# Graph message passing on one core: the vector products are added on VectorE, and GpSimd issues its gathers and scatters in pairs

## The chip, the cores and the metric

The kernel runs on one NeuronCore of a Trainium2 chip. The metric is device time in microseconds (us) for one execution; lower is better. Engine names in the rows: PE is TensorE, DVE is VectorE, ACT is ScalarE, POOL is GpSimd, SP is SyncE.

## The reference, cut to what matters

50,000 nodes with 160 features (64 scalars, 32 vectors of 3 components) and 50,000 edges sorted by `dst`.

```python
h = jnp.maximum(_layernorm(x, axis=-1), 0.0)
xs, xv = _split(h[dst], 64)            # gather, per edge
es, ev = _split(edge_attr_32, 8)
s1 = jnp.einsum('ea,eb,abc->ec',  xs, es, W1) * c1
s2 = jnp.einsum('eai,ebi,abc->ec', xv, ev, W2) * c2
v1 = jnp.einsum('ea,ebi,abc->eci', xs, ev, W3) * c3
v2 = jnp.einsum('eai,eb,abc->eci', xv, es, W4) * c4
tp = concat(s1 + s2, v1 + v2)          # scaled
agg = segment_sum(tp @ Wm + bm, src)   # scatter-add
out = x + h + concat(h, agg) @ Wu + bu
```

The change touches `s2`: it sums over the three components i, and the products of two components (i = 0 and i = 1) are added to each other before they meet the weight `W2`.

## The kernel before, in words

**Two stages.** First a pass over all nodes (layer norm, relu, node part of the output, transposed edge attributes), which writes `h_dram`, `et_dram` and the first part of `out`. Then the edge stage: 98 blocks (`NB`) of 512 edges, four groups of 128 edges each (`G = 4`). Block k uses slot q = k % 2 of every double buffer. Each engine has its own program with a loop over blocks, and semaphores tie them together; the order on each engine is the order in which its function `edge_block` is written.

**One block k, by engine.**

- GpSimd issues, for each group, an indirect DMA that gathers 128 rows of `h_dram` into `hg` for block k+2 (`gather`, L459), and one that scatter-adds 128 rows of `dd_s` into `out` for block k-2 (`scatter`, L469). Gathers of k+2 wait until PE has transposed block k out of the same slot (`s_aux`) and DVE has made the row numbers of block k-2 (`s_rows`). Scatters 0 and 2 of a block wait for ScalarE's copy of the messages (`s_mdc`) and until all earlier scatters have landed (`s_scat`). At the head of the block stand two additions (`add_products`, L488): products of component 1 into those of component 0, of block k-1.
- PE (L1012): transposes of the gathered rows of k+1 (`rows_to_columns`, L920), the contraction of block k-1 (`contract`), replication of the edge attributes for DVE's steps EV0 and EV1 of block k (`replicate`, L940), messages 0 and 1 of k-1, scalars of k+1, replication for EV2, messages 2 and 3 of k-1, replication for step ES of k+1. The last four matmuls of `contract` wait for the additions (`s_vsum`).
- DVE (L822): step ES (one product of 128x5120, L784), the counting of equal sources (`owners`, L804 to L813), then EV0, EV1, EV2, each two products of 128x1024 (L789, L791); `row_numbers` (L820) of block k-1 stands behind EV0. EV1 needs PE's replication, which waits for ES to be read; ES of block k+1 needs a replication that waits for EV1 of block k.
- ScalarE copies the transposed rows and the scalars out of PSUM, copies the contracted products (`copy_tp`, L627) and the messages (`copy_md`, L619).
- SP issues the loads of edge attributes and the replication of operands.

Of the kernel before, what the change touches and what calls it, by code (L numbers as in the profile page):

```python
# [7 lines left out]
ALU = mybir.AluOpType  # L8
# [13 lines left out]
G = 4  # L22
T = -(-N // (P * G)) * G
NB = T // G
# [21 lines left out]
STEPS = 4  # L46
ES, EV0, EV1, EV2 = range(STEPS)
# [37 lines left out]
def after(k, n):  # L85

    return not isinstance(k, int) or k >= n
# [18 lines left out]
def tp_message_passing(nc, x, src, dst, src_rows, e, w1, w2, w3, w4, wm, bm, wu, bu, out):  # L106
    ctx = ExitStack()
    with ctx:
# [301 lines left out]
        def _(pool):  # L410
# [22 lines left out]
            def wait(s, value):  # L433


                pool.wait_ge(s, value)
                pool.sem_inc(s_passed, 1)
# [20 lines left out]
            def gather(k, q, t):  # L458
                pool.indirect_dma_start(  # L459
                    out=hg[:, q, t, :], out_offset=None, in_=h_dram,  # L460
                    in_offset=bass.IndirectOffsetOnAxis(ap=dst_slot[:, q, t:t + 1], axis=0),
                ).then_inc(s_gath[q], 16)

            def scatter(k, q, t):
                if t in (0, 2):
                    wait(s_mdc, k * 4 + 3 + t // 2)
                    if after(k, 1) or t > 0:
                        wait(s_scat, k * (G * 16) + t * 16)
                pool.indirect_dma_start(  # L469
                    out=out, out_offset=bass.IndirectOffsetOnAxis(ap=row_slot[:, q, t:t + 1], axis=0),  # L470
                    in_=dd_s[:, q, t, :], in_offset=None, compute_op=ALU.add,
                ).then_inc(s_scat, 16)
# [7 lines left out]
            for q in range(RING2):  # L480
                pool.wait_ge(s_bst[q], 16 * (NB // RING))

            def add_products(k, q, h):

                if h == 0:
                    wait(s_prod, k * STEPS + EV1 + 1)
                to = prod[:, q, FIRST[EV0] + h, :]
                pool.tensor_tensor(to, to, prod[:, q, FIRST[EV1] + h, :], ALU.add).then_inc(s_vsum, 1)  # L488

            def edge_block(k, q, with_gather=True):  # L490

                if after(k, 1) and (with_gather or k <= NB):
                    for h in range(2):
                        add_products(k - 1, 1 - q, h)
                if with_gather:
                    wait(s_aux, k * AUX + V_ROWS + 1)
                    wait(s_dslot, k + 3)
                if after(k, 2):
                    wait(s_rows, k - 1)
                for t in range(G):  # L500
                    if with_gather:
                        gather(k + 2, q, t)
                    if after(k, 2):
                        scatter(k - 2, q, t)

            for k in range(4):
                edge_block(k, k % 2)
# [166 lines left out]
        def _(dve):  # L674
# [93 lines left out]
            def products(k, q, c, u):  # L768
                dve.wait_ge(s_rep, k * STEPS + u + 1)
                if u == ES:  # L770
                    dve.wait_ge(s_oper_s[q], (c + 1) * (4 * len(S_BY_DMA) * 16))
                    dve.wait_ge(s_oper_v[q], (c + 1) * (4 * len(V_BY_DMA) * 16))
                    dve.wait_ge(s_auxc, k * COPIES + XV1)
                    dve.wait_ge(s_mslot, k + 1)
                    if after(k, 2):
                        dve.wait_ge(s_contr, k - 1)
                if u == EV0:
                    dve.wait_ge(s_auxc, k * COPIES + Y3_B)
                banks = pair_of(u)
                op = operand[:, q]  # L780
                f = FIRST[u]
                if u == ES:
                    shape = [P, 2, 5, W]
                    last = v.tensor_tensor(prod[:, q, f:f + 10, :].rearrange("p (j n) w -> p j n w", j=2),  # L784
                                           op[:, None, XS:XS + 5, :].to_broadcast(shape),
                                           banks[:, :, None, :].to_broadcast(shape), ALU.mult)
                else:
                    i3 = EV.index(u)
                    v.tensor_tensor(prod[:, q, f:f + 2, :], op[:, XV + i3:XV + i3 + 1, :].to_broadcast([P, 2, W]),  # L789
                                    banks, ALU.mult)  # L790
                    last = v.tensor_tensor(prod[:, q, f + 2:f + 4, :], op[:, Y3:Y3 + 2, :], banks, ALU.mult)  # L791
                last.then_inc(s_prod, 1)

            def owners(k, q, c):


                dve.wait_ge(s_srl[q], (c + 1) * 16)
                dve.wait_ge(s_mslot, k + 1)
                if after(k, 2):
                    dve.wait_ge(s_md, (k - 2) * 4 + 4)  # L800
                for t in range(G):
                    odd = t % 2
                    hits = same[:, q, t // 2, odd:2 * odd + 1, :].rearrange("p a b -> p (a b)")
                    last = v.scalar_tensor_tensor(out=hits, in0=src_rep[:, q, P * (t - odd):P * (t + 1)],  # L804
                                                  scalar=srcf_slot[:, q, 0, t:t + 1],
                                                  in1=upto[:, 1 - odd:2, :].rearrange("p a b -> p (a b)"),
                                                  op0=ALU.is_equal, op1=ALU.mult, accum_out=count[:, t:t + 1])
                last.then_inc(s_count, 1)
                dve.wait_ge(s_count, k + 1)
                v.scalar_tensor_tensor(out=shift[:, :], in0=count[:, :], scalar=1.5, in1=srcf_slot[:, q, 1, :],  # L810
                                       op0=ALU.is_gt, op1=ALU.mult).then_inc(s_shift, 1)
                dve.wait_ge(s_shift, k + 1)
                v.tensor_tensor(row_f[:, q, :], shift[:, :], srcf_slot[:, q, 0, :], ALU.add).then_inc(s_same, 1)  # L813
# [8 lines left out]
            def edge_block(k, q, c):  # L822
                products(k, q, c, ES)
                owners(k, q, c)
                products(k, q, c, EV0)
                if after(k, 1):
                    row_numbers(k - 1, 1 - q)
                products(k, q, c, EV1)
                products(k, q, c, EV2)

            def split_bias():

# [22 lines left out]
        def _(pe):  # L855
# [93 lines left out]
            def contract(k, q, final=False):  # L949

                def to_s(half, w, x, start=False, stop=False):
                    for c in range(2):
                        r = mm(tp_s[half][c], w[:, V0 * c:V0 * (c + 1)], x, start=start, stop=stop)  # L953
                    return r

                pe.wait_ge(s_prod, k * STEPS + ES + 1)
                if final:
                    pe.wait_ge(s_tp, k * 2)
                else:
                    pe.wait_ge(s_auxc, (k + 1) * COPIES + Y3_B)  # L960
                e = prod[:, q, FIRST[ES]:FIRST[ES] + 10, :].rearrange("p (j n) w -> p j n w", j=2)
                y = [prod[:, q, FIRST[EV[i3]] + 2:FIRST[EV[i3]] + 4, :] for i3 in range(3)]
                d = [prod[:, q, FIRST[EV[i3]]:FIRST[EV[i3]] + 2, :] for i3 in range(3)]

                to_s(0, w1c[:, 0, 0, :], e[:, 0, 0, :], start=True)
                for i3 in range(2):
                    mm(tp_v[i3], w4c[:, 0, :], e[:, 0, 2 + i3, :], start=True, stop=False)
                to_s(0, w1c[:, 0, 1, :], e[:, 0, 1, :])
                for i3 in range(2):
                    mm(tp_v[i3], w4c[:, 1, :], e[:, 1, 2 + i3, :], start=False, stop=False)  # L970
                for j in range(2):
                    mm(tp_v2[j], w4c[:, j, :], e[:, j, 4, :], start=True, stop=False)
                to_s(1, w1c[:, 1, 0, :], e[:, 1, 0, :], start=True)
                to_s(0, w1c[:, 1, 1, :], e[:, 1, 1, :])
                pe.wait_ge(s_prod, k * STEPS + EV2 + 1)
                for i3 in range(2):
                    mm(tp_v[i3], sum_b[:, :], y[i3][:, 0, :], start=False, stop=False)
                for j in range(2):
                    mm(tp_v2[j], sum_b[:, :], y[2][:, j, :], start=False, stop=True)
                to_s(1, w2c[:, 0, :], d[2][:, 0, :])  # L980
                to_s(0, w2c[:, 1, :], d[2][:, 1, :])
                for i3 in range(2):
                    mm(tp_v[i3], sum_b[:, :], y[i3][:, 1, :], start=False, stop=True)
                pe.wait_ge(s_vsum, (k + 1) * 2)
                to_s(0, w2c[:, 0, :], d[0][:, 0, :], stop=True)
                to_s(1, w2c[:, 1, :], d[0][:, 1, :], stop=True).then_inc(s_contr, 1)

# [98 lines left out]
```

## Time and profile before

| | |
|---|---|
| median of 3 runs | 2072.17 us (2070.93 to 2072.47) |
| profiled execution, its own time | 2071.15 us |
| its span | 2069.4 us (1.75 us lie around it) |
| mean granted TensorE clock | 0.958 |
| first ES of the edge stage | 406.33 us |
| last ES of the edge stage | 2026.29 us |

The span is the time from the first to the last instruction of the profiled execution. The edge stage sets most of it: 98 ES instructions lie between 406.33 and 2026.29 us. Times in rows are us from the start of the span, unless marked ns. An engine's "idle before" a group is what it waited just before those instructions, with the engine, line or DMA whose end released it; "issue" means that nothing visible was waited for.

### The profile page before, as it was taken

The page shows a single profiled execution, that of the slowest core. Times are in us where ns is not written, and L with a number is a line of the kernel's source. Part 1 is how long each engine was busy: PE and PEld are TensorE (multiplying, and loading weights), DVE is VectorE, ACT ScalarE, POOL GpSimd, SP SyncE. Part 2 cuts the span into 40 slices and gives each one's busy share as a digit, 9 for nine tenths or more (in the row PEclk, how much of TensorE's full clock was granted, in tenths as well). Part 3 has the DMA queues.
Part 4 walks back from the last instruction along what each step waited for, and adds up shares of the span by engine and source line. Part 5 has one row for each costly group of instructions (what it writes and reads, how often), then busy time and mean ns, then how long its engine had stood idle before and what let it go on. Part 6 is the DMA issues. An engine that isn't in the chain of part 4 may idle for free.

```text
span 2069.4 us, 44724 instructions
## 1 busy us (share of the span) xinstructions
PE 1825.2 (88%) x13148; PEld 1081.0 (52%) x13148; DVE 1717.0 (83%) x3276; ACT 1275.2 (62%) x2554; POOL 1454.1 (70%) x1490
## 2 busy tenths in 40 slices
PE   6999999698988988889988989889888899898985
PEld 5888888444444444444444444444444444444443
DVE  7899999398887888888888887888888888888794
ACT  5777777566566666666666566666665566566662
POOL 4455555357777777777777777777777777777775
PEclk9999999799999999999999999999999999999998
DMA  5999999545554555555555555555555555555452
GB/s 174 343 342 314 315 312 301 160 99 107 105 113 100 117 106 108 109 104 111 105 105 107 105 112 102 112 110 108 106 109 109 105 105 107 108 110 105 101 116 34
DMA packets 198776, 290.84 MB, mean 141 GB/s; under 512 B 40834, under 2 KB 123309, under 8 KB 198747
## 3 DMA queue, kind: packets, MB, share of 16 engines
q1 hardware_dynamic: 123256, 226.13, 35.4%
q0 software_dynamic: 75264, 64.28, 22.5%
q8 instruction: 12, 0.20, 0.0%
q14 instruction: 18, 0.14, 0.0%
q10 hardware_dynamic: 226, 0.10, 0.0%
HBM read 107.10 MB, written 106.17 MB: 103 GB/s over the span
## 4 chain that ended last, share of the span: by engine, by line
PE 33%; DMA 18%; issue 17%; POOL 15%; ACT 10%; DVE 3%; SPq 1%; POOLq 1%; ACTq 0%; DVEq 0%
DMA out_rows<-dd_s,row_slot 12%; PE ps L953 11%; POOL out_rows L469 6%; DMA hg<-h_dram,dst_slot 5%; POOL prod L488 5%; POOL hg L459 5%; PE ps L865 3%; PE ps L920 3%; ACT prod L535 3%; PE ps L940 2%; ACT htb L544 2%; PE ps L1004 2%; PE ps L1003 2%; PE ps L867 2%; ACT et_w L548 2%
## 5 line engine op out<-in xcount | busy, mean ns | idle before, releaser
L469 POOL DMA_INDIRECT out_rows<-dd_s,row_slot x392 | 626.5, 1598 | 277.3 <-DMA out_rows<-dd_s,row_slot 164.2
L789 DVE TENSOR_TENSOR prod<-operand,ps 128x1024 f32<-128x1024 f32 x294 | 357.9, 1217 | 246.2 <-PE ps L940 235.7
L784 DVE TENSOR_TENSOR prod<-operand,ps 128x5120 f32<-128x5120 f32 x98 | 537.6, 5485 | 22.9 <-DMA operand<-ht_raw 22.9
L459 POOL DMA_INDIRECT hg<-h_dram,dst_slot x392 | 389.9, 995 | 125.5 <-issue 112.4
L953 PE MATMUL ps<-prod,w1c 128*32 128x512 f32 x1568 | 400.1, 657 | 0.0
L791 DVE TENSOR_TENSOR prod<-operand,ps 128x1024 f32<-128x1024 f32 x294 | 357.3, 1215 | 0.0
L488 POOL TENSOR_TENSOR prod<-prod 128x512 f32<-128x512 f32 x196 | 300.1, 1828 | 21.4 <-DVE prod L791 21.4
L920 PE MATMUL ps<-ident,hg 128*128 128x128 f32 x784 | 122.3, 306 | 177.9 <-DMA hg<-h_dram,dst_slot 177.8
L953 PE MATMUL ps<-prod,w2c 128*32 128x512 f32 x1568 | 268.9, 592 | 0.0
L603 ACT ACTIVATE operand<-ht_raw 32x512 f32<-32x512 f32 x392 | 245.7, 627 | 5.9
L592 ACT ACTIVATE operand<-ps 32x512 f32<-32x512 f32 x392 | 231.8, 591 | 5.9
L940 PE MATMUL ps<-et,rep 96*128 96x512 bf16 x784 | 221.7, 385 | 12.1 <-DVE prod L784 9.2
L586 ACT ACTIVATE ht_raw<-ps 128x512 f32<-128x512 f32 x98 | 58.6, 598 | 280.5 <-PE ps L920 265.4
L920 PEld LDWEIGHTS ps<-ident,hg 128*128 128x128 f32 x784 | 97.2, 155 | 223.3 <-issue 197.6
L619 ACT ACTIVATE m_s<-ps 128x320 f32<-128x320 f32 x196 | 85.8, 438 | 183.3 <-PE ps L1004 167.0
L883 PE MATMUL ps<-wta,hta 128*128 128x160 f32 x784 | 177.1, 308 | 0.0
L953 PEld LDWEIGHTS ps<-prod,w1c 128*32 128x32 f32 x1568 | 89.8, 119 | 159.8 <-issue 159.8
L884 PE MATMUL ps<-wtb,htb 128*128 128x160 f32 x784 | 171.4, 300 | 0.0
L1004 PE MATMUL ps<-wfb,tp 128*128 128x160 f32 x784 | 170.5, 299 | 0.0
L1003 PE MATMUL ps<-wfa,tp 128*128 128x160 f32 x784 | 170.5, 299 | 0.0
L940 PEld LDWEIGHTS ps<-et,rep 96*128 96x128 bf16 x784 | 60.7, 98 | 198.0 <-issue 155.6
L627 ACT ACTIVATE tp<-ps 128x512 f32<-128x512 f32 x196 | 106.4, 594 | 74.7 <-PE ps L953 67.0
(129 smaller groups left out, 3845.7 us busy)
## 6 DMA issues: line engine op xcount, KB each, us to landing
operand<-ht_raw SPq DMA_DIRECT2D x1176, 64.0 KB
h_dram<-prod SPq DMA_DIRECT2D x49, 640.0 KB, 5.3
out_rows<-prod SPq DMA_DIRECT2D x49, 640.0 KB, 3.6
src_rep<-srcf_dram SPq DMA_DIRECT2D x98, 256.0 KB
prod<-in_x SPq DMA_DIRECT2D x27, 640.0 KB, 7.1
prod<-in_x SPq DMA_DIRECT2D x22, 560.0 KB, 5.1
et_dram<-et_w SPq DMA_DIRECT2D x49, 192.0 KB, 5.4
et<-et_dram SPq DMA_DIRECT2D x98, 96.0 KB, 2.0
```

Source lines behind the costliest of these rows:

```text
L459: pool.indirect_dma_start(out=hg[:, q, t, :], out_offset=None, in_=h_dram, in_offset=bass.IndirectOffsetOnAxis(ap=dst_slot[:, q, t:t + 1], ...
L469: pool.indirect_dma_start(out=out, out_offset=bass.IndirectOffsetOnAxis(ap=row_slot[:, q, t:t + 1], axis=0), in_=dd_s[:, q, t, :], in_offs ...
L488: pool.tensor_tensor(to, to, prod[:, q, FIRST[EV1] + h, :], ALU.add).then_inc(s_vsum, 1)
L592: last = nc.scalar.activation(operand[V0 * r:V0 * (r + 1), q, XV + 2, :], ps[P - V0:P, 7, :], ACT.Copy)
L603: last = nc.scalar.activation(operand[V0 * r:V0 * (r + 1), q, XV + 1, :], ht_raw[S0 + V0:P, :], ACT.Copy)
L784: last = v.tensor_tensor(prod[:, q, f:f + 10, :].rearrange("p (j n) w -> p j n w", j=2), op[:, None, XS:XS + 5, :].to_broadcast(shape), ba ...
L789: v.tensor_tensor(prod[:, q, f:f + 2, :], op[:, XV + i3:XV + i3 + 1, :].to_broadcast([P, 2, W]), banks, ALU.mult)
L791: last = v.tensor_tensor(prod[:, q, f + 2:f + 4, :], op[:, Y3:Y3 + 2, :], banks, ALU.mult)
L920: r = nc.tensor.transpose(ps[:, bank, P * t:P * (t + 1)], hg[:, q, t, at:at + P], ident[:, :])
L940: last = mm(banks[:, j, :], rep[:, r, :], et[:, q, :], start=True, stop=True)
L953: r = mm(tp_s[half][c], w[:, V0 * c:V0 * (c + 1)], x, start=start, stop=stop)
L1003: mm(o, tp[:, 0, P * t:P * (t + 1)], wfa[:, :], start=False, stop=False)
```

## The change

GpSimd's two additions of 128x512 are gone. DVE adds both halves in one instruction of 128x1024, the last of its block, and signals `s_vsum` once a block; PE waits for k+1 signals where it waited for twice as many. On GpSimd the order of a block was gather 0, scatter 0, gather 1, scatter 1, gather 2, scatter 2, gather 3, scatter 3; now it is gathers 0 and 1, scatters 0 and 1, gathers 2 and 3, scatters 2 and 3.

```diff
-            def add_products(k, q, h):
-
-                if h == 0:
-                    wait(s_prod, k * STEPS + EV1 + 1)
-                to = prod[:, q, FIRST[EV0] + h, :]
-                pool.tensor_tensor(to, to, prod[:, q, FIRST[EV1] + h, :], ALU.add).then_inc(s_vsum, 1)
-
             def edge_block(k, q, with_gather=True):
-                if after(k, 1) and (with_gather or k <= NB):
-                    for h in range(2):
-                        add_products(k - 1, 1 - q, h)
                 if with_gather:
                     wait(s_aux, k * AUX + V_ROWS + 1)
                     wait(s_dslot, k + 3)
                 if after(k, 2):
                     wait(s_rows, k - 1)
-                for t in range(G):
+                for pair in ((0, 1), (2, 3)):
                     if with_gather:
-                        gather(k + 2, q, t)
+                        for t in pair:
+                            gather(k + 2, q, t)
                     if after(k, 2):
-                        scatter(k - 2, q, t)
+                        for t in pair:
+                            scatter(k - 2, q, t)
...
+            def add_products(k, q):
+
+                dve.wait_ge(s_prod, k * STEPS + EV1 + 1)
+                to = prod[:, q, FIRST[EV0]:FIRST[EV0] + 2, :]
+                v.tensor_tensor(to, to, prod[:, q, FIRST[EV1]:FIRST[EV1] + 2, :], ALU.add).then_inc(s_vsum, 1)
...
                 products(k, q, c, EV1)
                 products(k, q, c, EV2)
+                add_products(k, q)
...
-                pe.wait_ge(s_vsum, (k + 1) * 2)
+                pe.wait_ge(s_vsum, k + 1)
```

On GpSimd, the head of the loop's first block before the change; L488 are the additions, L459 gathers, L469 scatters, L436 the waits counted by `wait`:

```order
L488 TENSOR_TENSOR prod<-prod 128x512 [waits products_ready]
L488 TENSOR_TENSOR prod<-prod 128x512
L436 ISA
L436 REGISTER_ALU [waits aux_in_psum]
L459 DMA hg<-h_dram,dst_slot 128x160 [waits dst_slot_ready,row_numbers_ready]
L436 ISA
L436 REGISTER_ALU [waits messages_copied]
L469 DMA out_rows<-dd_s,row_slot 50256x160 [waits scattered]
L459 DMA hg<-h_dram,dst_slot 128x160
L469 DMA out_rows<-dd_s,row_slot 50256x160
L459 DMA hg<-h_dram,dst_slot 128x160
```

The same place after the change, from the first gather of the block to its last scatter:

```order
L459 DMA hg<-h_dram,dst_slot 128x160 [waits row_numbers_ready]
L459 DMA hg<-h_dram,dst_slot 128x160
L436 ISA
L436 REGISTER_ALU [waits messages_copied]
L469 DMA out_rows<-dd_s,row_slot 50256x160 [waits scattered]
L469 DMA out_rows<-dd_s,row_slot 50256x160
L459 DMA hg<-h_dram,dst_slot 128x160 x2
L436 REGISTER_ALU
L436 REGISTER_ALU [waits messages_copied]
L469 DMA out_rows<-dd_s,row_slot 50256x160 [waits scattered]
L469 DMA out_rows<-dd_s,row_slot 50256x160
```

The additions have left the head of the block, the second gather has moved ahead of the block's first wait for landed scatters, and the fourth ahead of the second.

On DVE, the end of the loop's second block before the change (L789 and L791 are the two products of EV2, L849 the loop's own instructions, L820 `row_numbers` of the last block, behind the loop):

```order
L789 TENSOR_TENSOR prod<-operand,ps 128x1024 [waits edge_replicated]
L791 TENSOR_TENSOR prod<-operand,ps 128x1024
L849 REGISTER_ALU
L849 COMPARE_AND_BRANCH
L820 CAST row_slot<-row_f 128x4 [waits scattered,same_source_ready]
```

And after it (the same two products are L781 and L783 there):

```order
L781 TENSOR_TENSOR prod<-operand,ps 128x1024 [waits edge_replicated]
L783 TENSOR_TENSOR prod<-operand,ps 128x1024
L790 TENSOR_TENSOR prod<-prod 128x1024 [waits products_ready]
L848 REGISTER_ALU
L848 COMPARE_AND_BRANCH
```

The addition stands behind EV2, and so ahead of ES of the next block; it waits for DVE's own signal of EV1.

## Rows read from the trace of the kernel before

**Rows 1.** Waits from 600 to 1900 us: us in total, times, longest.
```profile
DVE prod L789 <- PE ps L940: 194.9, 68, 7.8
PE ps L920 <- DMA hg<-h_dram,dst_slot: 141.5, 70, 4.9
```

**Rows 2.** POOL in order of time, one block: start, length, [idle before <- releaser].
```profile
1206.09 3.09 POOL L488 TENSOR_TENSOR prod<-prod 128x512 f32<-128x512 f32 x2
1209.34 0.99 POOL L459 DMA_INDIRECT hg<-h_dram,dst_slot  x1 [0.16 <-DMA out_rows<-dd_s,row_slot]
1210.63 1.59 POOL L469 DMA_INDIRECT out_rows<-dd_s,row_slot  x1 [0.30 <-issue]
1212.53 0.99 POOL L459 DMA_INDIRECT hg<-h_dram,dst_slot  x1 [0.30 <-issue]
1213.83 1.59 POOL L469 DMA_INDIRECT out_rows<-dd_s,row_slot  x1 [0.30 <-issue]
...
1218.41 1.59 POOL L469 DMA_INDIRECT out_rows<-dd_s,row_slot  x1 [1.69 <-DMA out_rows<-dd_s,row_slot]
...
1221.61 1.59 POOL L469 DMA_INDIRECT out_rows<-dd_s,row_slot  x1 [0.30 <-issue]
1222.66 3.09 POOL L488 TENSOR_TENSOR prod<-prod 128x512 f32<-128x512 f32 x2
```

**Rows 3.** The chain that ended last, 1216 to 1245 us: start, length, what.
```profile
1237.07 2.67 DMA hg<-h_dram,dst_slot
```

**Rows 4.** DVE in order of time, second block (no wait in it) and the last ES.
```profile
422.76 5.49 DVE L784 TENSOR_TENSOR prod<-operand,ps 128x5120 f32<-128x5120 f32 x1
...
429.92 1.22 DVE L789 TENSOR_TENSOR prod<-operand,ps 128x1024 f32<-128x1024 f32 x1
...
435.65 1.22 DVE L791 TENSOR_TENSOR prod<-operand,ps 128x1024 f32<-128x1024 f32 x1
436.78 5.48 DVE L784 TENSOR_TENSOR prod<-operand,ps 128x5120 f32<-128x5120 f32 x1
...
2026.29 5.48 DVE L784 TENSOR_TENSOR prod<-operand,ps 128x5120 f32<-128x5120 f32 x1
```

**Rows 5.** DVE groups, 600 to 1900 us: busy, mean ns of one | idle before.
```profile
L810 DVE SCALAR_TENSOR_TENSOR shift<-count,srcf_slot 128x4 f32<-128x4 f32 x77 | 12.7, 165 | 2.7
```

**Rows 6.** PE in order of time: parts of two blocks and the third's start.
```profile
1206.72 1.09 PE L920 MATMUL ps<-ident,hg 128*128 128x128 f32 x8 [2.71 <-DMA hg<-h_dram,dst_slot]
...
1215.58 1.04 PE L940 MATMUL ps<-et,rep 96*128 96x512 bf16 x4
...
1223.05 1.09 PE L920 MATMUL ps<-ident,hg 128*128 128x128 f32 x8 [0.22 <-DMA hg<-h_dram,dst_slot]
...
1230.21 1.04 PE L940 MATMUL ps<-et,rep 96*128 96x512 bf16 x4
...
1236.77 0.60 PE L940 MATMUL ps<-et,rep 96*128 96x512 bf16 x2
1239.89 1.09 PE L920 MATMUL ps<-ident,hg 128*128 128x128 f32 x8 [2.52 <-DMA hg<-h_dram,dst_slot]
```

**Rows 7.** POOL near the end, where no gathers are left.
```profile
2041.09 1.56 POOL L469 DMA_INDIRECT out_rows<-dd_s,row_slot  x1 [0.16 <-issue]
2042.95 1.56 POOL L469 DMA_INDIRECT out_rows<-dd_s,row_slot  x1 [0.30 <-issue]
2047.16 1.56 POOL L469 DMA_INDIRECT out_rows<-dd_s,row_slot  x1 [2.65 <-DMA out_rows<-dd_s,row_slot]
```

**Rows 8.** ACT near the end: the copy of messages 2 of block 96.
```profile
2037.41 0.44 ACT L619 ACTIVATE dd_s<-ps 128x320 f32<-128x320 f32 x1 [1.53 <-PE ps L1009]
```

**Rows 9.** All of line L804: duration ns min/median/max, first and last start.
```profile
L804 DVE SCALAR_TENSOR_TENSOR same<-src_rep,srcf_slot,upto x392: 339/434/544, 411.7 to 2032.6; 128x128 f32<-128x128 f32 x196
```

**Rows 10.** DVE in order of time: one L804 at the time of a scatter.
```profile
1210.89 0.47 DVE L804 SCALAR_TENSOR_TENSOR same<-src_rep,srcf_slot,upto 128x256 f32<-128x256 f32 x1
```

**Rows 11.** One stretch: length, busy us of PE, PEld, DVE, ACT, POOL, granted clock, DMA.
```profile
1208.00:1212.00 4.00, 4.00 (x24) 0.98 (x20) 3.69 (x11) 3.88 (x7) 3.54 (x3) 0.58 0.45 106
```

## Prediction

> **What bounds the kernel now.** I read the sums of waits first, since no engine is busy all the time in the edge stage. DVE's longest wait is for PE's replications (L940), 194.9 us between 600 and 1900 us, and PE's is for gathered rows, 141.5 us [rows 1]. So DVE waits for PE, PE waits for the gathers, and the gathers are issued by GpSimd: the next view is GpSimd's in order of time. Its block runs from the additions at 1206.09 to the next additions at 1222.66, 16.57 us, and there is one wait in it: 1.69 us ahead of scatter 2, until scatter 1 has landed [rows 2]. Every other gap is the 0.3 us or less between two DMA instructions. In this block GpSimd waits for no other engine, so it sets the pace. The mean block agrees: ES of block 1 starts at 422.76 and that of block 97 at 2026.29, 1603.53 us for 96 blocks, 16.70 us each [rows 4].
>
> How fast could the others go? DVE's block 1 had no wait in it: from ES to ES 436.78 - 422.76 = 14.02 us [rows 4]. PE's block from 1223.05 ends with the replication for ES at 1236.77 + 0.60 = 1237.37, so 14.32 us; then PE sits idle 2.52 us until the next gather lands [rows 6]. With GpSimd out of the way the pace would be about that of PE and DVE.
>
> **GpSimd's side of the change.** Before, the block is made of: additions to first gather 3.25 (1206.09 to 1209.34), gather 1.29, scatter 0 to scatter 1 3.20 (a gather between), scatter 1 to scatter 2 4.58 (1213.83 to 1218.41, the landing), scatter 2 to 3 3.20, scatter 3 to the additions 1.05: sum 16.57 [rows 2].
>
> Now the additions are gone and both gathers of a pair stand where the landing is awaited. Two scatters with nothing between start 1.86 us apart at the end of the program (2041.09, 2042.95), and there the next one starts 4.21 us after the second [rows 7]; beside gathers that was 4.58 [rows 2]. The gathers inside take 1.90 + 2 x 1.30 = 4.50 after scatter 1's start, so they fit under 4.58. The new cycle is 2 x (1.90 + 4.58) = 12.96 us; with 4.21 for the landing the gathers would end last and it would be 2 x (1.90 + 4.50) = 12.80. No row shows paired scatters amid gathers and full traffic, so from above I have only that GpSimd decides again if scatter 1 to scatter 2 takes more than (15.2 - 3.8) / 2 = 5.7 us. I take 12.96. The order matters: without the additions but alternating, the cycle would be 2 x (3.20 + 4.58) = 15.56, longer than DVE's new block below.
>
> The gathers that are moved now stand behind waits of the scatters. Gathers 2 and 3 of block k+2 sit behind scatter 0 of block k-2, which waits for the copy of messages 2; near the end that copy finishes 2037.41 + 0.44 - 2026.29 = 11.56 us after ES [rows 4, 8]. Scatters 0 and 1 (3.8) and gather 2 (1.3) then come first, so the last gather is issued 16.7 us after ES of block k-1 and lands 2.67 later [rows 3], at 19.4. PE wants it after EV1 of block k: 7.16 from ES to EV0 (422.76 to 429.92 [rows 4]) and four products of 1.13 make 11.7, plus one period of 15.2, 26.9. That leaves 7 us. What is behind the gathers on the queue are scatters 2 and 3, which wait for their landing anyway. SP's queue is untouched. The wait for `s_vsum` remains on PE, behind most of the contraction.
>
> **DVE's side.** One addition of 128x1024 is added per block, both inputs in SBUF. No row shows that shape with both inputs in SBUF. The nearest are DVE's products of 128x1024: 1.22 us long, and 1.13 from start to start (435.65 to 436.78 [rows 4]). In a queue without waits the second counts; the first is the bound from above, and zero from below is excluded since nothing hides it: DVE's next ES stands behind it. The addition waits for DVE's own EV1, which ended while EV2's two products ran; I allow what L810 shows, which also waits for DVE itself: 2.7 us over 77, 0.035 each [rows 5]. So DVE's block becomes 14.02 + 1.13 + 0.035 = 15.185 us; with 1.22 for the addition 15.28.
>
> **Does anything else hold this pace?** PE's 14.32 is below it. The tightest loop across engines goes from EV1 of block k over the replication for ES (0.60), the transposes and the contraction (1223.05 to 1230.21, 7.16), the first half of the next replication (0.52) to EV0 and EV1 of block k+1 (4 x 1.13): 12.8 us [rows 4, 6]. The addition ends 1.2 us after EV2, and PE wants it at the end of a contraction that takes some 6 us: hidden; without that cover it would cost PE its 1.2 us, still inside 15.2. So DVE is late next, by nothing: it becomes the bound and its waits go to about zero.
>
> One rule of the Trainium skill speaks against the edit. What the row shows first: the counting on L804 also has two inputs in SBUF, `src_rep` and `upto`; one at 1210.89, in the middle of a scatter's issue at 1210.63, took 0.47 us [rows 2, 10], and the longest of all 392 took 0.544 [rows 9]. The rule ("SBUF — State Buffer", section "Who interferes with whom") says that a VectorE instruction with two SBUF inputs contends with a GpSimd instruction that reads SBUF, and that the second to issue blocks fully. By that rule the addition could be held for as long as a scatter is issued (rival 1); by the rows it is not held.
>
> **The sum.** 96 blocks x (16.703 - 15.185) = 145.7 us less. ES of block 1 comes 1.165 later, since block 0 has its addition too (before, DVE did not wait there): 1.2 more. At the end, GpSimd's scatters of block 96 stood behind the additions of block 97 and began at 2041.09 [rows 7]; without them they can begin when the messages are copied, 2037.85 [rows 8], and every later scatter follows by landings: 3.2 less. Together -147.7, from the profiled execution's own 2071.15: 1923.4. The median of the runs is 1.0 above that execution, so 1924 us.
>
> **The rivals.**
> 1. *The addition is held by GpSimd* (slower). By the phases above it ends DVE's block 14 to 15 us after ES, just when scatters 0 and 1 of 12 to 15.5 us are issued. Held for a whole scatter, 1.59 us [rows 2], the block is 16.78 and the time 1923.4 + 96 x 1.59 = 2076. It eats the gain from 1.54 us per block on. Against it: L804 [rows 9, 10]. Chance 0.04.
> 2. *GpSimd stays the bound* because a pair of scatters lands later than one at a time. If scatter 1 to scatter 2 takes 6.0 instead of 4.58, its cycle is 2 x 7.9 = 15.8, and the time 1923.4 + 96 x 0.6 = 1981. For it: in the old order 3.2 us lay between two scatters, now 1.9. Against: 4.21 behind a pair at the end [rows 7]. Chance 0.07.
> 3. *PE becomes the bound by its clock.* After an idle time of 2.71 us [rows 6] the granted clock was 0.58 of full speed over 4 us [rows 11], near the lower of its two levels (1.2 of 2.4 GHz), and the stretch from transposes to replication took 1215.58 - 1206.72 = 8.86 instead of 7.16. A block at that price takes 14.32 + 1.70 = 16.02. In every block: 1923.4 + 96 x 0.83 = 2003; in every second, 1963. Against: PE's long idle times go with the late gathers, and about 0.9 us a block is left. Chance 0.09.
> 4. *The order brings nothing*: scatter 1 starts no sooner behind scatter 0 than it did with a gather between, 3.20 us. With 4.58 for the landing GpSimd's cycle is then 15.56, above DVE's block, and the time 1923.4 + 96 x 0.375 = 1959. Against: 1.86 at the end [rows 7]. Chance 0.04.
>
> **How the numbers follow.** DVE-bound at about 15.2: chance 0.76, by itself 1914 (0.1 us a block less, which takes the addition to 1.03) to 1943 (0.2 us a block more: the addition at 1.22 and small waits). The rivals take 0.24; rival 4 and about half of rival 3, 0.08, lie below 1966. A twentieth of the forecast's own chance may fall outside its range. A measurement of this kernel tells 0.2%, 4 us, from no change. Faster: all but rival 1, 0.95; slower 0.04; same 0.01. The range that leaves out no more than 2 in 10: 1910 to 1966.
>
> **What would show it.** In the profile after: POOL idle ahead of its gathers or scatters by messages or row numbers, no longer only by landings; ES to ES on DVE 15.2 with no wait ahead of L781 (today's L789); the new addition 1.2 us long and 1.13 to the next ES; PE's wait for gathers near zero and a granted clock of nearly 1. I am wrong if the addition takes well over 1.3 us or DVE waits ahead of it (rival 1), if POOL still has no idle time but landings and scatter 1 to 2 is over 5.7 (rival 2), or if DVE still waits for PE with PE at a low clock (rival 3).

## The result and the profile after

The changed kernel takes 1933.85 us (median of 4 runs, 1931.23 to 1936.51) against 2071.73 before (4 runs): a ratio of 0.9335, interval 0.9318 to 0.9351. The forecast was 1924 with a range of 1910 to 1966. The profiled execution took 1936.51 us; its span is 1934.8, and the other 1.7 lie outside it.

The page of the changed kernel first, its line of busy times and the first line of the chain that ended last:

```profile
PE 1796.0 (93%) x13148; PEld 1058.5 (55%) x13148; DVE 1824.5 (94%) x3374; ACT 1275.7 (66%) x2554; POOL 1259.6 (65%) x1294
...
DVE 61%; issue 15%; PE 9%; ACT 9%; DVEq 2%; SPq 2%; DMA 1%; POOL 0%; ACTq 0%; POOLq 0%
```

The chain runs through DVE now, and GpSimd has no share in it. The waits of the changed kernel between 600 and 1800 us (total, times, longest) answer to [rows 1]; L939 and L776 are the lines of replication and of ES there:

```profile
POOL hg L459 <- issue: 155.8, 275, 2.3
...
POOL hg L459 <- ACT dst_slot L560: 86.3, 40, 2.2
...
PE ps L939 <- DVE prod L776: 41.8, 79, 0.6
...
POOL out_rows L469 <- DMA out_rows<-dd_s,row_slot: 0.8, 1, 0.8
```

Neither of the two rows of [rows 1] is left: DVE waits for no replication, PE for no gather. PE waits for DVE instead, 0.53 us a block, at the replication for EV1, which needs ES to be read. GpSimd waits for the index slots of its gathers, and in all that time a single time for a landing. Its order of time, one block, answers to [rows 2]:

```profile
1217.98 1.02 POOL L459 DMA_INDIRECT hg<-h_dram,dst_slot  x1 [2.20 <-ACT dst_slot L560]
1219.31 0.98 POOL L459 DMA_INDIRECT hg<-h_dram,dst_slot  x1 [0.30 <-issue]
1220.59 2.14 POOL L469 DMA_INDIRECT out_rows<-dd_s,row_slot  x1 [0.30 <-issue]
1223.04 1.59 POOL L469 DMA_INDIRECT out_rows<-dd_s,row_slot  x1 [0.30 <-issue]
...
1227.54 1.63 POOL L469 DMA_INDIRECT out_rows<-dd_s,row_slot  x1 [0.30 <-issue]
1229.47 1.59 POOL L469 DMA_INDIRECT out_rows<-dd_s,row_slot  x1 [0.30 <-issue]
1233.33 1.02 POOL L459 DMA_INDIRECT hg<-h_dram,dst_slot  x1 [2.27 <-issue]
```

From scatter 1 to scatter 2 pass 4.50 us, all of them filled by the two gathers: the landing is over by then. The block ends with about 2.2 us of waiting for work. One number is new: the first scatter takes 2.14 us where it took 1.59 in [rows 2].

DVE in order of time in the changed kernel, block 1 and one inside the loop (L776 is ES, L781 and L783 the products, L790 the addition, L811 the end of the counting, which is L813 before), answers to [rows 4]:

```profile
426.98 5.49 DVE L776 TENSOR_TENSOR prod<-operand,ps 128x5120 f32<-128x5120 f32 x1
...
434.05 0.16 DVE L811 TENSOR_TENSOR row_f<-shift,srcf_slot 128x4 f32<-128x4 f32 x1
434.13 1.22 DVE L781 TENSOR_TENSOR prod<-operand,ps 128x1024 f32<-128x1024 f32 x1
...
1205.88 5.48 DVE L776 TENSOR_TENSOR prod<-operand,ps 128x5120 f32<-128x5120 f32 x1
...
1212.96 0.16 DVE L811 TENSOR_TENSOR row_f<-shift,srcf_slot 128x4 f32<-128x4 f32 x1
1213.15 1.22 DVE L781 TENSOR_TENSOR prod<-operand,ps 128x1024 f32<-128x1024 f32 x1
...
1218.89 1.22 DVE L783 TENSOR_TENSOR prod<-operand,ps 128x1024 f32<-128x1024 f32 x1
1220.02 1.22 DVE L790 TENSOR_TENSOR prod<-prod 128x1024 f32<-128x1024 f32 x1
1221.15 5.48 DVE L776 TENSOR_TENSOR prod<-operand,ps 128x5120 f32<-128x5120 f32 x1
...
1893.03 5.48 DVE L776 TENSOR_TENSOR prod<-operand,ps 128x5120 f32<-128x5120 f32 x1
```

From ES of block 1 to that of block 97 it is 1893.03 - 426.98 = 1466.05 us, 15.271 a block (before 16.703, forecast 15.185). The addition costs what its neighbours cost, 1.13 from start to start. But between the end of the counting and EV0 something small has come: in block 1 EV0 starts 0.08 ahead of L811's end, inside the loop 0.03 behind it (1212.96 + 0.16 = 1213.12, 1213.15). That is 0.11 us a block, more than the missing 0.086; two experiments below are about it.

### The profile page after: what moved, and what is told of

Read it like the earlier page. It is cut to its first block, busy times and chain, and to the rows that moved or that the text cites. A ratio compares the mean times of both kernels' runs of the same rounds, so it can differ in the third digit from the quotient of the medians.

```text
span 1934.8 us, 44434 instructions
## 1 busy us (share of the span) xinstructions
PE 1796.0 (93%) x13148; PEld 1058.5 (55%) x13148; DVE 1824.5 (94%) x3374; ACT 1275.7 (66%) x2554; POOL 1259.6 (65%) x1294
## 4 chain that ended last, share of the span: by engine, by line
DVE 61%; issue 15%; PE 9%; ACT 9%; DVEq 2%; SPq 2%; DMA 1%; POOL 0%; ACTq 0%; POOLq 0%
DVE prod L776 27%; DVE prod L783 12%; DVE same L802 7%; DVE prod L781 6%; DVE prod L790 6%; PE ps L939 3%; PE ps L864 3%; ACT prod L527 3%; ACT htb L536 2%; PE ps L866 2%; ACT et_w L540 2%; ACT prod L526 1%; DVE shift L808 1%; DMA out_rows<-dd_s,row_slot 1%; SPq L287 1%
## 5 line engine op out<-in xcount | busy, mean ns | idle before, releaser
L469 POOL DMA_INDIRECT out_rows<-dd_s,row_slot x392 | 679.9, 1734 | 147.2 <-issue 120.7
L459 POOL DMA_INDIRECT hg<-h_dram,dst_slot x392 | 391.9, 1000 | 334.1 <-issue 203.3
L776 DVE TENSOR_TENSOR prod<-operand,ps 128x5120 f32<-128x5120 f32 x98 | 537.1, 5480 | 24.3 <-DMA operand<-ht_raw 24.2
L781 DVE TENSOR_TENSOR prod<-operand,ps 128x1024 f32<-128x1024 f32 x294 | 357.8, 1217 | 2.5
L783 DVE TENSOR_TENSOR prod<-operand,ps 128x1024 f32<-128x1024 f32 x294 | 357.0, 1214 | 0.0
L952 PE MATMUL ps<-prod,w1c 128*32 128x512 f32 x1568 | 355.9, 596 | 0.0
L939 PE MATMUL ps<-et,rep 96*128 96x512 bf16 x784 | 239.4, 387 | 75.5 <-DVE prod L776 62.2
L939 PEld LDWEIGHTS ps<-et,rep 96*128 96x128 bf16 x784 | 44.8, 97 | 311.2 <-DVE prod L783 114.6
L952 PEld LDWEIGHTS ps<-prod,w1c 128*32 128x32 f32 x1568 | 82.7, 110 | 134.3 <-issue 134.3
L602 ACT ACTIVATE operand<-ps 128x512 f32<-128x512 f32 x196 | 106.4, 595 | 63.0 <-PE ps L930 63.0
L802 DVE SCALAR_TENSOR_TENSOR same<-src_rep,srcf_slot,upto 128x128 f32<-128x128 f32 (+1 forms) x392 | 141.7, 418 | 0.0
L952 PEld LDWEIGHTS ps<-prod,w2c 128*32 128x32 f32 x1568 | 71.2, 110 | 117.4 <-issue 117.4
L1002 PEld LDWEIGHTS ps<-wfa,tp 128*128 128x128 f32 x784 | 128.5, 191 | 4.0
```

Of the source, the lines that this page charges most:

```text
L459: pool.indirect_dma_start(out=hg[:, q, t, :], out_offset=None, in_=h_dram, in_offset=bass.IndirectOffsetOnAxis(ap=dst_slot[:, q, t:t + 1], ...
L469: pool.indirect_dma_start(out=out, out_offset=bass.IndirectOffsetOnAxis(ap=row_slot[:, q, t:t + 1], axis=0), in_=dd_s[:, q, t, :], in_offs ...
L939: last = mm(banks[:, j, :], rep[:, r, :], et[:, q, :], start=True, stop=True)
L1002: mm(o, tp[:, 0, P * t:P * (t + 1)], wfa[:, :], start=False, stop=False)
```

## The experiments

Blocks are counted from ES of block 1 to ES of block 97 in the profiled execution, divided by 96, as above. Ratios are to the kernel before, timed beside the same runs: its median was 2074.34 us beside the first four experiments, 2075.31 beside the changed kernel's second timing and the two runs with the waits ahead of the counting's own wait, and 2071.75 beside the two with the waits ahead of the third count.

**The order alone undone.** The changed kernel with the alternating order of before:

```diff
-                for pair in ((0, 1), (2, 3)):
+                for t in range(G):
                     if with_gather:
-                        for t in pair:
-                            gather(k + 2, q, t)
+                        gather(k + 2, q, t)
                     if after(k, 2):
-                        for t in pair:
-                            scatter(k - 2, q, t)
+                        scatter(k - 2, q, t)
```

> VectorE adds as in the change, but GpSimd keeps the alternating order of before. Theory (the pairs are needed, GpSimd's cycle of alternating DMAs without additions is 2 x (3.20 + 4.58) = 15.56 us, above VectorE's 15.27 of the changed kernel's trace): GpSimd still sets the pace, 1934 + 96 x 0.29 = 1962 us, and more (up to 1990) if the addition holds a scatter each block, as the 2.1 us scatters of the changed kernel suggest. Rival (the order brings nothing, the additions alone did it): VectorE sets the pace, 1934 us.

Measured: 1972.52 us (1963.03 to 1975.64), ratio 0.951 (0.9488 to 0.9533); the profiled execution has 15.60 us a block. The waits from 600 to 1750 us there:

```profile
POOL out_rows L469 <- DMA out_rows<-dd_s,row_slot: 217.8, 135, 3.4
...
PE ps L917 <- DMA hg<-h_dram,dst_slot: 71.7, 65, 3.2
```

GpSimd waits for landings again, 135 times in some 74 blocks, and PE for gathers. Undoing the order gives back 36 to 39 us of the gain (by ratios or medians), and the forecast's cycle of 15.56 is near. The profiled execution, 1963.03 us, is the fastest of the four; for the median, 9.5 us longer, it would be about 15.70 a block (an estimate: 15.60 and 9.5 / 96). The price of a scatter held by the addition, for which the expectation left room, is then 0.04 to 0.14 us a block at most.

**The order alone done.** The kernel before, with the pairs and with both additions still at the head of GpSimd's block:

```diff
-                for t in range(G):
+                for pair in ((0, 1), (2, 3)):
                     if with_gather:
-                        gather(k + 2, q, t)
+                        for t in pair:
+                            gather(k + 2, q, t)
                     if after(k, 2):
-                        scatter(k - 2, q, t)
+                        for t in pair:
+                            scatter(k - 2, q, t)
```

> Pairs as in the change, but both additions stay on GpSimd at the head of its block. Theory (what counts is how much of GpSimd's work lies in the waits for landings): its cycle is 1.90 + 4.58 + 1.90 + 1.05 + 3.25 + 2.60 = 15.28 us in place of 16.70, so 2072 - 96 x 1.42 = 1935 us (1925 to 1950), as fast as the whole change. Rival (taking the additions off GpSimd is what brought the gain): 2060 to 2072 us.

Measured: 1939.45 us (1937.5 to 1942.1), ratio 0.9343 (0.9322 to 0.9364), 15.29 us a block. GpSimd in order of time there:

```profile
1206.10 3.11 POOL L488 TENSOR_TENSOR prod<-prod 128x512 f32<-128x512 f32 x2
1209.37 1.01 POOL L459 DMA_INDIRECT hg<-h_dram,dst_slot  x1 [0.16 <-issue]
...
1214.08 1.58 POOL L469 DMA_INDIRECT out_rows<-dd_s,row_slot  x1 [0.30 <-issue]
...
1218.57 1.62 POOL L469 DMA_INDIRECT out_rows<-dd_s,row_slot  x1 [0.30 <-issue]
1220.50 1.58 POOL L469 DMA_INDIRECT out_rows<-dd_s,row_slot  x1 [0.30 <-issue]
1221.53 3.11 POOL L488 TENSOR_TENSOR prod<-prod 128x512 f32<-128x512 f32 x2
```

No scatter waits for a landing: GpSimd is packed from end to end and sets the pace. The run's ratio of 0.9343 can't be told from the whole change's 0.9335. So the two halves of the change do not add up: the order alone takes 135 us off, moving the additions alone (the run above) 102, both together 138. Once the order is right GpSimd with both additions needs 15.29 and DVE with them 15.27: moving them exchanges one bound for another of almost the same length.

**No addition at all** (its part of the sum is left out):

```diff
-                add_products(k, q)
...
-                pe.wait_ge(s_vsum, k + 1)
```

> The changed kernel without the addition at all (the products of component 1 are left out of the sum, TensorE doesn't wait for it). Theory (the addition lies on VectorE's path with its full 1.13 us): VectorE's block falls from 15.27 to 14.14, TensorE's own 14.32 takes over at about 14.4, so 1934 - 96 x 0.87 = 1850 us (1840 to 1862). Rival (something else stands at 15.2 and the addition is under its cover): 1925 to 1934 us.

Measured: 1823.62 us (1822.61 to 1825.14), ratio 0.8789 (0.877 to 0.8808), 14.15 us a block: 110 us below the changed kernel, 1.12 a block, so the addition lies on DVE's path with its price of 1.13, or all but 0.01 of it. It went lower than expected, since PE's own block is shorter than the 14.32 of the forecast. PE in order of time there, from transposes to transposes:

```profile
1199.79 1.04 PE L918 MATMUL ps<-ident,hg 128*128 128x128 f32 x8
1206.90 1.04 PE L938 MATMUL ps<-et,rep 96*128 96x512 bf16 x4
...
1213.55 0.60 PE L938 MATMUL ps<-et,rep 96*128 96x512 bf16 x2
1213.99 1.04 PE L918 MATMUL ps<-ident,hg 128*128 128x128 f32 x8
```

PE is never idle and needs 1213.99 - 1199.79 = 14.20 (14.15 in the mean). The forecast had ended a block with the replication's 0.60 of [rows 6]; the next matmul starts 0.44 after that one. DVE without the addition needs 15.27 - 1.13 = 14.14, so the two engines end level here, and the run does not tell which of them sets the pace.

**Half of the addition on each engine.** DVE adds one 128x512, GpSimd the other at the head of its block, each with its own semaphore; pairs as in the change:

```diff
+            def add_half(k, q):
+                wait(s_prod, k * STEPS + EV1 + 1)
+                to = prod[:, q, FIRST[EV0] + 1, :]
+                pool.tensor_tensor(to, to, prod[:, q, FIRST[EV1] + 1, :], ALU.add).then_inc(s_vsum_p, 1)
...
-                to = prod[:, q, FIRST[EV0]:FIRST[EV0] + 2, :]
-                v.tensor_tensor(to, to, prod[:, q, FIRST[EV1]:FIRST[EV1] + 2, :], ALU.add).then_inc(s_vsum, 1)
+                to = prod[:, q, FIRST[EV0], :]
+                v.tensor_tensor(to, to, prod[:, q, FIRST[EV1], :], ALU.add).then_inc(s_vsum, 1)
...
+                pe.wait_ge(s_vsum_p, k + 1)
                 to_s(1, w2c[:, 1, :], d[0][:, 1, :], stop=True).then_inc(s_contr, 1)
```

> VectorE adds one half (128x512, about 0.60 us from start to start), GpSimd the other at the head of its block, DMAs in pairs. Theory: VectorE's block is 15.27 - 0.53 = 14.74, GpSimd's cycle about 1.90 + 4.58 + 1.90 + 1.05 + 1.7 + 2.6 = 13.7 and TensorE's 14.4 stay below, so 1934 - 96 x 0.53 = 1883 us (1870 to 1900). Rival (GpSimd's addition and VectorE's hold each other on SBUF, or GpSimd's half comes too late for the contraction): 1915 us or more.

Measured: 1879.12 us (1878.73 to 1880.08), ratio 0.9056 (0.9037 to 0.9075), 14.72 us a block. DVE in order of time there:

```profile
1216.57 0.69 DVE L799 TENSOR_TENSOR prod<-prod 128x512 f32<-128x512 f32 x1
1217.17 5.48 DVE L785 TENSOR_TENSOR prod<-operand,ps 128x5120 f32<-128x5120 f32 x1
```

The half costs 0.60 from start to start, GpSimd's half fits into the time it otherwise waits, and the gain is 55 us on the change.

**Where the missing 0.09 us a block lie.** First the changed kernel once more, beside two edits of it:

> The changed kernel once more, beside the next two on the same chip: 1934 us (1930 to 1938) by every theory, with VectorE's block at 15.27.

Measured: 1933.39 us (1931.42 to 1935.91), ratio 0.9318 (0.9305 to 0.9331).

DVE's two waits for EV0 (replication, scalars copied) stand right ahead of EV0, behind the last tiny instruction of the counting. In the first edit they move ahead of the counting's own first wait:

```diff
-                dve.wait_ge(s_rep, k * STEPS + u + 1)
+                if u != EV0:
+                    dve.wait_ge(s_rep, k * STEPS + u + 1)
...
-                if u == EV0:
-                    dve.wait_ge(s_auxc, k * COPIES + Y3_B)
...
                 last.then_inc(s_count, 1)
+                dve.wait_ge(s_rep, k * STEPS + EV0 + 1)
+                dve.wait_ge(s_auxc, k * COPIES + Y3_B)
                 dve.wait_ge(s_count, k + 1)
```

> The changed kernel, with VectorE's two waits for EV0 placed ahead of the wait for its own counting, so that they are worked off while VectorE still computes. Theory (the 0.09 us a block that the prediction missed are these waits: in the loop EV0 starts 0.03 after the row numbers' end, in the block without a loop 0.08 ahead of it): the block falls by 0.11 to 15.16 and the time by 96 x 0.11 = 10 us against the changed kernel, to 1924 (1920 to 1928). Rival (the 0.09 come from somewhere else, such as VectorE held on SBUF by GpSimd): 1934, no change.

Measured: 1929.58 us (1928.99 to 1931.03), ratio 0.9298 (0.9285 to 0.9311), 15.24 a block: 3.8 us gained, not 10. EV0 did come 0.11 earlier against the counting's end, but L809, the first instruction behind the new place, came later: its idle time, the last number of this group of 600 to 1800 us, is 8.7 us over 78 where the changed kernel has 2.7 over 79.

```profile
L809 DVE SCALAR_TENSOR_TENSOR shift<-count,srcf_slot 128x4 f32<-128x4 f32 x78 | 12.8, 163 | 8.7
```

So the same waits were put ahead of the third of the four counts, with two counts still to run behind them:

```diff
                 for t in range(G):
+                    if t == 2:
+                        dve.wait_ge(s_rep, k * STEPS + EV0 + 1)
+                        dve.wait_ge(s_auxc, k * COPIES + Y3_B)
                     odd = t % 2
```

> As the run that puts the waits for EV0 ahead of the wait for the counting (1929.6 us, where EV0 gained 0.11 us a block but the counting's end lost 0.08), but with them ahead of the third of the four counts, where VectorE has two more instructions to run while they are worked off. Theory (the 0.09 us are the working off of waits with nothing to run behind them): the whole 0.11 comes, 15.16 a block, 1923 us (1920 to 1926). Rival (the cost of these waits only moves from one place to the next): 1929.5 or 1933.

Measured: 1922.23 us (1921.32 to 1925.48), ratio 0.9278 (0.9265 to 0.9292), 15.158 us a block. The rows of DVE there, and below them the group that answers to L809:

```profile
1218.68 0.16 DVE L813 TENSOR_TENSOR row_f<-shift,srcf_slot 128x4 f32<-128x4 f32 x1
1218.76 1.21 DVE L780 TENSOR_TENSOR prod<-operand,ps 128x1024 f32<-128x1024 f32 x1
```

```profile
L810 DVE SCALAR_TENSOR_TENSOR shift<-count,srcf_slot 128x4 f32<-128x4 f32 x79 | 12.9, 163 | 2.7
```

EV0 starts 0.08 ahead of the row numbers' end, as in block 1, and the counting ends no later. The whole 0.11 a block is there: 15.271 - 15.158 makes 10.8 us over 96 blocks. The medians say 11.2; the ratios say 8.3, as the kernel before was 3.6 us faster beside this run.

**The two edits that helped, together.** Halves, first with the waits ahead of the counting's wait, then ahead of the third count:

> Half of the addition on each of VectorE and GpSimd as in the run of the halves (1879 us, block 14.73), with the waits for EV0 ahead as well. Theory of the waits: 14.62 a block, 1879 - 10 = 1869 us (1865 to 1873). Rival (TensorE or GpSimd is already as late as VectorE there): 1879.

Measured: 1876.51 us (1875.96 to 1877.93), ratio 0.9042 (0.9029 to 0.9054), 14.69 a block: a gain of 2.6, as small a part as without the halves.

> Half of the addition on each engine, with the waits for EV0 ahead of the third count. Theory: 14.62 a block, 1868 us (1865 to 1872). Rival (the cost moves): 1876 to 1879.

Measured: 1867.79 us (1867.01 to 1869.08), ratio 0.9013 (0.9 to 0.9025), 14.61 a block. This beats both kernels, the changed one by some 65 us. PE's 14.15, from the run without the addition, is what it would meet next; no run here went that far.

## Why the prediction was right, and where it was not

**The bound moves from GpSimd to DVE: right.** After the change DVE has no wait inside the edge stage and GpSimd waits for work. The order was needed as the forecast worked it out: alternating gives 15.60 a block in the profiled execution, forecast 15.56. What the forecast did not work out is the converse, that the order without the move gives 15.29; it spoke of GpSimd's cycle with pairs only where the additions were gone.

**GpSimd's cycle: near enough.** Scatter 1 to scatter 2 takes 4.50, set by the gathers, not 4.58 set by the landing; that is the case the forecast named as its lower bound. Scatters 2 and 3 start 1.93 apart, scatters 0 and 1, where the addition holds the first, 2.45 (forecast 1.90 for both). With 4.50 twice that is a cycle of 13.4 us (forecast 12.96), still far below DVE's block. Rivals 2 and 4 fall with it.

**The addition: right.** 1.13 from start to start, all of it on the path (1.12 by the run without it). The 0.035 us allowed for its wait on DVE's own signal did not come: the products of EV2 cover it.

**DVE's block without the addition: mis-sized.** This is the term that missed. The forecast took 14.02 from block 1. That block is written out ahead of the loop; the blocks inside the loop take 0.11 us more between the counting and EV0, 0.12 in all. The run with the waits ahead of the third count removes just that, and its block is 15.158, near the forecast's 15.185. Over 96 blocks the miss, 0.12 less the allowance of 0.035 that did not come, is 0.086 x 96 = 8.3 us. In the profile of before it hid behind DVE's waits for PE, which came in the same place, ahead of EV0:

```profile
1216.31 1.22 DVE L789 TENSOR_TENSOR prod<-operand,ps 128x1024 f32<-128x1024 f32 x1 [4.55 <-PE ps L940]
```

**The end: 1.9 us more than forecast.** From the last ES to the end of the span are 1934.8 - 1893.03 = 41.8 us, the forecast's sum has 2069.4 - 2026.29 - 3.2 = 39.9. The first scatter of block 96 starts 12.4 us after that ES, where the forecast had 11.6, and the second, issued during the last addition, takes 2.46 us in place of 1.56 [rows 7]. The beginning differs too: ES of block 0 came at 409.87 in this execution (406.33 before; 406.4 when the same kernel was profiled again), 3.5 us that vary from execution to execution. The sum closes: 8.3, 1.9 and 3.5, less 0.5 since ES of block 1 came only 0.68 us later behind block 0's addition and not 1.165, make 13.2, against 1936.51 - 1923.4 = 13.1 for this execution. The median is 10 us above the forecast.

**The rule on SBUF: it holds, on the other side.** The Trainium skill ("SBUF — State Buffer", section "Who interferes with whom") says that a VectorE instruction with two SBUF inputs and a GpSimd instruction that reads SBUF block each other, and that the one issued second waits. The trace agrees where the addition starts first: all scatters between 600 and 1750 us in the changed kernel, and in the one without the addition (ns, min/median/max):

```profile
L469 POOL DMA_INDIRECT out_rows<-dd_s,row_slot x302: 1586/1614/2177, 601.3 to 1748.6; - x151
```

```profile
L469 POOL DMA_INDIRECT out_rows<-dd_s,row_slot x326: 1586/1614/1643, 600.3 to 1749.0; - x163
```

The scatter at 1220.59 started 0.57 into the addition of 1220.02, which had 0.65 still to run, and took 2.14 us, 0.51 more than the 1.63 of the scatter at 1227.54. The other side shows nothing: all 98 additions in the changed kernel,

```profile
L790 DVE TENSOR_TENSOR prod<-prod x98: 1216/1219/1222, 423.8 to 1907.1; 128x1024 f32<-128x1024 f32 x98
```

are within 6 ns of each other. So rival 1 had the mechanism but the wrong victim, and the victim had 2.2 us to spare. In the changed kernel's steady state the addition comes first. The other order is in the trace of the alternating run (L788 is the addition there, L774 is ES):

```profile
1804.67 1.59 POOL L469 DMA_INDIRECT out_rows<-dd_s,row_slot  x1 [0.31 <-ACT dd_s L609]
1804.81 1.22 DVE L788 TENSOR_TENSOR prod<-prod 128x1024 f32<-128x1024 f32 x1
1805.94 5.48 DVE L774 TENSOR_TENSOR prod<-operand,ps 128x5120 f32<-128x5120 f32 x1
```

The scatter had started 0.14 us earlier, and neither waited: 1.59 for the scatter, 1.22 and 1.13 to ES for the addition. In that trace 31 additions began in the middle of a scatter, and none took over 1.22. Here the rows differ from the rule, by which the addition would have waited. The most that a trace shows of a held DVE is about 0.07 us: in the changed kernel the counts of 128x256 that began 0.06 to 0.09 us ahead of a scatter took 0.51 to 0.55 in place of 0.48.

**PE's clock: rival 3 did not come.** The granted clock is 0.987 over the profiled execution and 1.00 in every 200 us from 600 to 1800, and no idle time of PE in that stretch is over 0.6 us.

## What to carry to other kernels

When a queue waits for a landing, count what else could be issued in that wait before moving work off the queue: here the order of eight DMAs was worth nearly the whole gain by itself, and moving the additions only made a second engine the bound. When two engines have almost the same need, split the moved work. And take an engine's pace from blocks inside the loop, not from the one written out ahead of it.

## What the runs showed of the hardware

Two waits that are already satisfied cost DVE 0.11 us a block where they stand behind an instruction of 0.16 us; put one step ahead of that they cost 0.08 (L809's idle time, 8.7 over 78 against 2.7 over 79), and with two counts of 0.35 and 0.5 us still to run behind them nothing. In block 1, ahead of the loop, they cost nothing where they were; there they compare with constants, in the loop with a register, but that this is the difference wasn't tried by itself. An indirect scatter that starts some 0.6 us into DVE's addition of 128x1024 with both inputs in SBUF takes 2.1 us instead of 1.6; one that starts before the addition keeps its 1.6 and leaves the addition at 1.22 (31 times in the alternating run). Two indirect scatters issued back to back, with two gathers behind them, have landed 4.5 us after the second one's start, no later than one scatter with a gather between (4.58).
